# Two products of zeros behind each key part on TensorE

## The chip, the core and the metric

The kernel runs on one core of a Trainium2 chip. TensorE (PE in the profile) multiplies matrices into PSUM, VectorE (DVE) and ScalarE (ACT) work element by element, GpSimd (POOL) issues the indirect gathers here, and SyncE (SP) issues plain loads and stores. Each engine runs its own list of instructions, and semaphores join the lists. The metric is the device time of one execution in microseconds, smaller being better; the kernel before has a median of 4766.72 us over three runs (4763.8 to 4802.59).

## The reference, cut to what matters

`x` is 6250 nodes of 256 numbers, and a graph has 200,000 edges sorted by target. The output adds three branches: a graph attention layer over the edges, an attention of second order between the nodes without a softmax (the mix), and, behind both, a mixture of eight experts.

```python
xn = _layernorm(x)
x = x + gnn(xn, src, dst) + mix(xn[None])[0]      # stage 1 to 3 of the kernel
x = x + ffn(_layernorm(x)[None])[0]               # stage 4

# mix, for each of 8 heads, with k and q normalised, D = 32, vN = [1, v] / N
kv_mod = einsum('bhni,bhnj,bhne->bhije', kn, kn, vN)   # second order
kv     = einsum('bhnd,bhne->bhde', kn, vN)             # first order
y = 0.5 * einsum('bhni,bhnj,bhije->bhne', qn, qn, kv_mod) + scale**2 * einsum('bhnd,bhde->bhne', qn, kv) + scale**4 * vsum
```

## The kernel before, in words

Stage 1 normalises and projects the nodes, with the edges sorted beside it on DVE. Stage 3 works through the edges in 440 steps of 512, as 110 laps of four steps, and does the mix beside them. Stage 4 holds the experts.

One edge step `k` goes through every engine. POOL gathers 4 times 128 rows of the projected table (line 760), into one of four slots of `G`; before it fills a slot again it waits until step `k - 3`, by the wait `gw_done, k.n - 3`, has been weighed. DVE makes one-hot matrices of the targets (`one_hot`, line 1342), adds up the scores (`scores`, lines 1354 to 1357), weighs the gathered rows (`weigh`, line 1363) and adds the result to the node sums (`add`, line 1374). ACT copies the transposed one-hot out of PSUM (`copy_oht`, line 964) and takes the exponentials (line 972). PE transposes the one-hot (`transpose_oh`, line 1766), sums the weighed rows (`sum_rows`, line 1790) and fetches the row scores (`row_scores`, lines 1777 and 1780).

The mix takes its two halves beside these steps. In the first 52 laps, the key stretch, the pairs of heads are taken in turn: 13 laps for each of four pairs, 49 tiles of nodes in each. DVE makes the products of the keys of a tile (`features`, lines 1383 to 1386), and PE adds the tile up in `kv_part` (line 1799), into banks 5 and 6, which stay open for the whole pair. In the next 49 laps, the query stretch, PE transposes the features of the queries into banks 3 to 5 (`ft_part`, line 1824) and multiplies them (`y_part`, lines 1832 and 1835).

The order on PE is written out by hand in `lap`. For each step it is: transposes of step `k + 2`, `sum_rows(k)`, `row_scores(k + 2)`, and then what `extra` holds, which is one `kv_part` in the key stretch. PE takes its instructions in this order. `row_scores` waits for ACT's copy, the transposes wait for DVE's one-hot, and `sum_rows` waits for DVE's weighed rows. `open_kv` (line 1758) is a product of zeros that opens banks 5 and 6 once for each pair.

Of the kernel before, what the change touches and what calls it, by code (L numbers as in the profile page):

```python
# [24 lines left out]
P = 128  # L25
# [115 lines left out]
def _build(nc, t, ctx):  # L141
    def sb(name, shape, dt=F32):
        return ctx.enter_context(nc.sbuf_tensor(name, shape, dt))
# [26 lines left out]
    zero_b = sb("zero_b", [P, P], BF16)  # L170
# [143 lines left out]
    pbank = [ctx.enter_context(nc.psum_tensor(f"bank{i}", [P, 512], F32)) for i in range(8)]  # L314
# [1367 lines left out]
    def _(pe):  # L1682
# [3 lines left out]
        for m in range(2):  # L1686
            for c in range(2):
                ins = pe.matmul(pbank[0][:, m * 2 * GH:(m + 1) * 2 * GH], wt[:, c, m * P:(m + 1) * P], a_blk[:, c, :],
                                start=(c == 0), stop=(c == 1))
# [103 lines left out]
        def kv_part(pair, j, s):  # L1793

            pe.wait_ge(feat_done, 3 * (NT * pair + 4 * j + s + 1))
            for hh in range(2):
                v1 = unit_in[:, s, 2 * XD + hh * V1:2 * XD + (hh + 1) * V1]
                for bnk, f in ((5, feat[:, s % 2, hh, :]), (6, feat_tail[:, s % 2, hh, :])):
                    ins = pe.matmul(pbank[bnk][HEAD2 * hh:HEAD2 * hh + V1, 0:MAIN if bnk == 5 else HEAD2], v1, f,  # L1799
                                    start=False, stop=False, skip_group_check=True)  # L1800
            ins.then_inc(kv_parts, 1)

        def kv_turn(pair):

            pe.wait_ge(kvt_copied, pair + 1)
            if pair:
                pe.wait_ge(kvc_copied, 2 * pair)
            for c in range(4):
                ins = pe.transpose(pbank[7][:, c * P:(c + 1) * P], kvT[:, c * P:(c + 1) * P], ident[:])
            ins.then_inc(kvc_made, 1)  # L1810
            pe.wait_ge(kvc_copied, 2 * pair + 1)

            pe.transpose(pbank[7][:, 0:P], kvT[:, MAIN:MAIN + 2 * HEAD2], ident[:]).then_inc(kvc_made, 1)
# [69 lines left out]
        for pair in range(PAIRS):  # L1883
            l0 = pair * KL
            open_kv()
            lap(l0, lambda s: kv_part(pair, 0, s))
            with pe.Fori(1, KL - 1) as j:
                lap(j + l0, lambda s: kv_part(pair, j, s))
            lap(l0 + KL - 1, lambda s: kv_part(pair, KL - 1, s) if s == 0 else None)
            kv_turn(pair)  # L1890
# [150 lines left out]
```

## Time and profile before

| | us |
|---|---|
| median of three runs | 4766.72 |
| lowest and highest run | 4763.8 and 4802.59 |
| the profiled execution, its time | 4786.3 |
| its span, first to last instruction | 4784.4 |
| PE, DVE, POOL, ACT busy | 3531.9, 2685.2, 2609.6, 1363.6 |

The page shows where time is busy, not what sets the end. The rows below go stretch by stretch. In a timeline, a bracket at the end of a row is the idle time of the engine before the row, and what ended it; "issue" is a wait for nothing that the profile shows, and "remote" a semaphore whose writer it could not name. PEclk is the granted clock of TensorE as a share of full speed: its two levels are 1.2 and 2.4 GHz, so 0.84 is a mix of the two. Ends of matmuls are modelled, so starts are the safer numbers.

### The profile page before, as it was taken

To read this page: it belongs to the slowest core of one execution; us is meant where nothing else is said; L and a number is where in the kernel's file an instruction comes from. 1 tells how busy PE (TensorE), PEld (TensorE's weight loads), DVE (VectorE), ACT (ScalarE), POOL (GpSimd) and SP (SyncE) were. 2 spreads that over 40 slices of the span, in tenths; PEclk is the share of its full clock that TensorE was granted. 3 is DMA by queue.
4 is the path that set the end of the run, shared out by engine and by line. 5 is a ranking of instruction groups with operands and counts; after the bars stand their busy time and mean duration, and the time that the engine had idled before them with its cause. 6 is when DMAs were issued, how large, how long until landed. Compare 5 with 4: busy or idle time off the path is not lost.

```text
span 4784.4 us, 85878 instructions
## 1 busy us (share of the span) xinstructions
PE 3531.9 (74%) x24677; PEld 2541.1 (53%) x24677; DVE 2685.2 (56%) x5936; ACT 1363.6 (29%) x4294; POOL 2609.6 (55%) x2666
## 2 busy tenths in 40 slices
PE   5888557777686767788888888898866337477674
PEld 2333234545454544577767777777754226366564
DVE  8888956666575666555555555555544544233112
ACT  3666411111111111133333333333321013133221
POOL 4566466778877677765555665566666020320232
PEclk7667678888887888899999999999987658799898
DMA  2222133443433433422222222222323124365465
GB/s 63 77 77 79 63 86 90 111 124 99 145 95 93 132 93 93 138 80 80 79 79 81 81 81 79 80 82 82 82 80 85 62 97 147 128 194 166 146 221 167
DMA packets 300552, 492.43 MB, mean 103 GB/s; under 512 B 76192, under 2 KB 215262, under 8 KB 300184
## 3 DMA queue, kind: packets, MB, share of 16 engines
q0 software_dynamic: 94960, 262.48, 19.6%
q1 hardware_dynamic: 198460, 222.19, 14.9%
q10 hardware_dynamic: 7020, 6.40, 0.5%
q8 instruction: 54, 0.88, 0.1%
q14 instruction: 58, 0.48, 0.0%
HBM read 393.60 MB, written 97.27 MB: 103 GB/s over the span
## 4 chain that ended last, share of the span: by engine, by line
PE 23%; another core or an unknown queue 12%; issue 8%; ACT 4%; DMA 4%; DVE 3%; ACTq 2%; POOL 1%; SPq 1%; DVEq 0%; POOLq 0%
PE bank L1835 4%; DMA room<-xs_dram 3%; PE bank L1973 3%; PE bank L1790 3%; PE bank L1766 2%; PE bank L1985 2%; PE bank L1824 2%; ACTq L961 1%; ACT room L1011 1%; ACT OHT L964 1%; PE bank L1832 1%; PE bank L1931 1%; PE bank L1780 1%; PE bank L1919 1%
## 5 line engine op out<-in xcount | busy, mean ns | idle before, releaser
L760 POOL DMA_INDIRECT room<-table,room x1760 | 1911.8, 1086 | 1002.7 <-DVE room L1363 494.6
L1790 PE MATMUL bank<-room 128*128 128x260 f32 x3520 | 960.7, 418 | 51.3 <-issue 26.5
L1363 DVE TENSOR_TENSOR room<-room 128x1024 f32<-128x1024 f32 x440 | 539.0, 1225 | 745.7 <-ACT room L972 588.9
L1790 PEld LDWEIGHTS bank<-room 128*128 128x128 f32 x3520 | 699.3, 209 | 194.9 <-issue 62.7
L964 ACT ACTIVATE OHT<-bank 128x512 bf16<-128x512 f32 x440 | 262.7, 597 | 1719.6 <-remote 992.9
L1383 DVE TENSOR_TENSOR room<-room 128x1024 f32<-128x1024 f32 x392 | 477.6, 1218 | 0.0
L1766 PE MATMUL bank<-ident,room 128*128 128x128 f32 x1760 | 331.2, 315 | 88.5 <-issue 45.3
L1711 PE MATMUL bank<-room 128*128 128x264 f32 (+1 forms) x588 | 310.1, 669 | 67.1 <-issue 35.6
L1641 DVE TENSOR_TENSOR room<-bank,room 128x256 f32<-128x256 f32 x119 | 50.6, 425 | 544.8 <-PE bank L1985 423.8
L1835 PE MATMUL bank<-room,kvm 128*33 128x128 f32 x3136 | 353.3, 307 | 0.6 <-issue 0.4
L1777 PE MATMUL bank<-neg_big,ones_b 1*128 1x32 bf16 x440 | 82.2, 187 | 345.6 <-ACTq L966 253.2
L1354 DVE TENSOR_TENSOR room<-bank,room 128x16 f32<-128x16 f32 x440 | 75.4, 171 | 463.9 <-remote 267.4
L1777 PEld LDWEIGHTS bank<-neg_big,ones_b 1*128 1x128 bf16 x440 | 40.4, 92 | 513.0 <-ACTq L966 262.0
L1342 DVE TENSOR_TENSOR room<-iota_f,row_step 128x512 f32<-128x512 f32 x440 | 308.4, 701 | 0.5 <-DVE room L1332 0.2
L1835 PEld LDWEIGHTS bank<-room,kvm 128*33 128x33 f32 x3136 | 279.5, 123 | 47.2 <-issue 10.0
L1766 PEld LDWEIGHTS bank<-ident,room 128*128 128x128 f32 x1760 | 211.1, 156 | 159.7 <-issue 111.2
L1973 PE MATMUL bank<-room 128*128 128x128 f32 x1904 | 259.6, 292 | 26.9 <-issue 26.9
L1011 ACT ACTIVATE room<-bank 128x512 f32<-128x512 f32 (+1 forms) x588 | 256.6, 490 | 59.2 <-remote 45.4
L1973 PEld LDWEIGHTS bank<-room 128*128 128x128 f32 x1904 | 248.8, 210 | 27.1 <-issue 27.0
L1799 PE MATMUL bank<-room 128*33 128x512 f32 (+1 forms) x1568 | 262.6, 460 | 0.0
L1780 PE MATMUL bank<-rowt,OHT 128*128 128x8 bf16 x7040 | 246.9, 167 | 0.1
L1711 PEld LDWEIGHTS bank<-room 128*128 128x128 f32 x588 | 137.5, 258 | 199.8 <-issue 143.7
(278 smaller groups left out, 5088.8 us busy)
## 6 DMA issues: line engine op xcount, KB each, us to landing
room<-in_W1x SPq DMA_DIRECT2D x119, 514.0 KB
room<-table,room POOLq DMA_INDIRECT x1760
kv_dram<-room SPq DMA_DIRECT2D x49, 324.0 KB, 2.2
room<-kv_dram SPq DMA_DIRECT2D x196, 81.0 KB
room<-xs_dram SPq DMA_DIRECT2D x119, 128.0 KB
y_dram<-room SPq DMA_DIRECT2D x119, 128.0 KB
xs_dram<-room SPq DMA_DIRECT2D x10, 1408.0 KB
q_dram<-room SPq DMA_DIRECT2D x49, 192.0 KB, 1.9
```

Source lines behind the costliest of these rows:

```text
L760: pool.indirect_dma_start(G[:, k.slot, u, :], None, table, bass.IndirectOffsetOnAxis(ap=ixbuf[:, k.slot, u:u + 1].bitcast(I32), axis=0)).t ...
L964: o.mark(act.activation(OHT[:, s, :, :].rearrange("p u n -> p (u n)"), pbank[0][:, :], ACT.Copy))
L1011: act.activation(featT[:, s % 2, lo:lo + w, :].rearrange("p c n -> p (c n)"), pbank[3 + j][:, 0:w * P], ACT.Copy).then_inc(ft_copied, 1)
L1342: dve.tensor_tensor(OH[:, s, :, :], iota_f[:].unsqueeze(1).to_broadcast([P, U, P]), row_step[:, bass.ds(k.n, 1), :].rearrange("p a u -> p ...
L1363: dve.tensor_tensor(Gw[:, h, :, 0:C].rearrange("p u (h d) -> p u h d", h=GH), G[:, s, :, 0:C].rearrange("p u (h d) -> p u h d", h=GH), ove ...
L1383: dve.tensor_tensor(f.rearrange("p h (d i) -> p h d i", i=MD), over(x, [[XD, 2], [0, h], [1, MD]]), over(x, [[XD, 2], [1, h], [1, MD]]), A ...
L1711: ins = pe.matmul(out, xnT[:, s, c, :], w[:, c, :], start=(c == 0), stop=(c == 1 and bias is None))
L1766: ins = pe.transpose(pbank[0][:, u * P:(u + 1) * P], OH[:, s, u, :], ident[:])
L1780: ins = pe.matmul(out[:, u * w:(u + 1) * w], OHT[:, s, u, :], rowt[:, s, j * w:(j + 1) * w], start=False, stop=(j == 3), skip_group_check= ...
L1790: ins = pe.matmul(pbank[1 + h][:, 0:TW], OH[:, s, u, :], Gw[:, h, u, :], start=(u == 0), stop=(u == U - 1))
L1835: ins = pe.matmul(out[HEAD2 * hh:HEAD2 * hh + V1, :], kvm[:, 2 * s + hh, c, :], featT[:, s % 2, hh * FCH + c, :], start=False, stop=(c == ...
L1973: ins = pe.matmul(pbank[4 + n % 2][:, c * P:(c + 1) * P], w1_t[:, s, kc * HID + c * P:kc * HID + (c + 1) * P], xT_t[:, n % 2, kc, :], star ...
```

## The change

At the end of `kv_part`, behind the increment of `kv_parts`, PE gets two more products: 128 columns of bf16 zeros as weights, 512 columns of the same zeros as the moving side, written to the whole of bank 3. Nothing reads them, nothing waits for them and they signal nothing. `kv_part` is called 196 times, so these are 392 products.

```diff
@@ kv_part
                     ins = pe.matmul(pbank[bnk][HEAD2 * hh:HEAD2 * hh + V1, 0:MAIN if bnk == 5 else HEAD2], v1, f,
                                     start=False, stop=False, skip_group_check=True)
             ins.then_inc(kv_parts, 1)
+            for _ in range(2):
+                pe.matmul(pbank[3][:, :], zero_b[:], zero_b[:].unsqueeze(1).to_broadcast([P, 4, P]), start=True, stop=True, skip_group_check=True)
```

On PE, in the first lap of a pair, this is the order before: row scores (1777, 1780), the key part (1799), the next transposes (1766) and sums (1790).

```order
64 L1777 MATMUL bank<-neg_big,ones_b 128x32
65 L1780 MATMUL bank<-rowt,OHT 128x8 x16
66 L1799 MATMUL bank<-room 33x512
67 L1799 MATMUL bank<-room 33x64
68 L1799 MATMUL bank<-room 33x512
69 L1799 MATMUL bank<-room 33x64
70 L1766 MATMUL bank<-ident,room 128x128 x4
71 L1790 MATMUL bank<-room 128x260 x4
```

And this is the same place with the change, with the waits of each row.

```order
93 L1777 MATMUL bank<-neg_big,ones_b 128x32 [waits z_done,oht_copied]
94 L1780 MATMUL bank<-rowt,OHT 128x8 x16
95 L1799 MATMUL bank<-room 33x512 [waits feat_done]
96 L1799 MATMUL bank<-room 33x64
97 L1799 MATMUL bank<-room 33x512
98 L1799 MATMUL bank<-room 33x64
99 L1803 MATMUL bank<-zero_b 128x512 x2
100 L1766 MATMUL bank<-ident,room 128x128 [waits oht_copied,oh_done]
101 L1766 MATMUL bank<-ident,room 128x128 x3
102 L1790 MATMUL bank<-room 128x260 [waits gw_done]
```

The products of zeros (line 1803) have no wait of their own. They stand ahead of the wait of the transposes for `oh_done`, the wait of the sums for `gw_done`, and the wait of the next row scores for `oht_copied`. Nothing moves on the other engines.

## Rows read from the trace of the kernel before

**Rows 1.** The page: span, busy time of the engines, granted clock by slices.

```profile
span 4784.4 us, 85878 instructions
PE 3531.9 (74%) x24677; PEld 2541.1 (53%) x24677; DVE 2685.2 (56%) x5936; ACT 1363.6 (29%) x4294; POOL 2609.6 (55%) x2666
...
PEclk7667678888887888899999999999987658799898
```

**Rows 2.** Stretches: busy us (instructions) by engine, clock; quiet, disturbed, key, query.

```profile
1057.00:1255.00 198.00, 156.70 (x1209) 101.12 (x1206) 132.08 (x322) 33.48 (x97) 163.34 (x161) 0.90 0.38 100
1456.00:1968.00 512.00, 370.70 (x2826) 242.59 (x2825) 311.71 (x758) 79.88 (x231) 362.39 (x382) 0.82 0.38 107
640.00:1968.00 1328.00, 980.51 (x7494) 641.33 (x7495) 833.38 (x2031) 214.47 (x621) 995.39 (x1022) 0.84 0.39 109
2061.00:3500.00 1439.00, 1265.04 (x11037) 1023.58 (x11037) 809.68 (x1974) 517.92 (x1322) 861.70 (x940) 0.94 0.29 80
```

**Rows 3.** Stretches of POOL's gathers alone, line 760: busy us (count), clock.

```profile
1057.00:1255.00 198.00, 154.55 (x129) 0.90 0.38 100
1456.00:1968.00 512.00, 339.05 (x306) 0.82 0.38 107
640.00:1968.00 1328.00, 931.88 (x818) 0.84 0.39 109
```

**Rows 4.** POOL's gathers from 640 to 1968 us: idle before them, by releaser.

```profile
  issue: 213.2, 768
  DVE room L1363: 112.5, 25
```

**Rows 5.** Waits of the quiet stretch, 1057 to 1255 us: total, times, longest.

```profile
PE bank L1766 <- DVE room L1342: 23.4, 14, 2.0
...
PE bank L1766 <- issue: 9.0, 6, 2.0
...
PE bank L1777 <- issue: 0.6, 1, 0.6
```

**Rows 6.** Waits of the disturbed stretch, 1456 to 1968 us.

```profile
ACT OHT L964 <- remote: 235.2, 29, 16.5
...
PE bank L1777 <- ACTq L966: 91.8, 18, 11.7
...
POOL room L760 <- DVE room L1363: 68.9, 15, 6.4
```

**Rows 7.** PE in order of time, 723 to 746 us: start, us, line, idle before.

```profile
723.99 1.17 PE L1799 MATMUL bank<-room 128*33 128x512 f32 x8
725.09 0.66 PE L1766 MATMUL bank<-ident,room 128*128 128x128 f32 x4
...
728.04 1.17 PE L1799 MATMUL bank<-room 128*33 128x512 f32 x8
...
732.09 1.17 PE L1799 MATMUL bank<-room 128*33 128x512 f32 x8
...
742.77 0.20 PE L1777 MATMUL bank<-neg_big,ones_b 1*128 1x32 bf16 x1 [7.17 <-ACTq L966]
742.91 0.58 PE L1780 MATMUL bank<-rowt,OHT 128*128 128x8 bf16 x16
743.43 2.14 PE L1799 MATMUL bank<-room 128*33 128x512 f32 x8
745.50 0.90 PE L1766 MATMUL bank<-ident,room 128*128 128x128 f32 x3
```

**Rows 8.** The next key part, and the last step of PE without idle.

```profile
749.11 1.10 PE L1799 MATMUL bank<-room 128*33 128x512 f32 x5
1956.10 1.17 PE L1799 MATMUL bank<-room 128*33 128x512 f32 x8
...
1960.15 1.06 PE L1799 MATMUL bank<-room 128*33 128x512 f32 x4
```

**Rows 9.** The opening products of zeros at 1318 us, and their mean.

```profile
1318.12 0.69 PE L1758 MATMUL bank<-zero_b 128*128 128x512 bf16 x2
1318.62 1.09 PE L1766 MATMUL bank<-ident,room 128*128 128x128 f32 x4
...
L1758 PE MATMUL bank<-zero_b 128*128 128x512 bf16 x4 | 2.5, 622 | 0.0
```

**Rows 10.** One stall, 1480 to 1489 us, all engines in order of time.

```profile
1480.81 3.57 PE L1790 MATMUL bank<-room 128*128 128x260 f32 x8 [0.85 <-issue]
...
1488.12 0.60 ACT L964 ACTIVATE OHT<-bank 128x512 bf16<-128x512 f32 x1 [13.99 <-remote]
1488.89 0.20 PE L1777 MATMUL bank<-neg_big,ones_b 1*128 1x32 bf16 x1 [4.52 <-ACTq L966]
```

## The prediction, made before the changed kernel ran

> **What bounds the kernel now.** I began with the page. No engine is busy throughout, and TensorE's granted clock is lowest in the first half [rows 1]. The change touches only the key stretch, about 640 to 1968 us, so I cut that out with the view of stretches. PE is busy 980.5 of 1328 us there at a granted clock of 0.84, and POOL 995.4 us [rows 2].
>
> PE looks close to the bound, but POOL is closer. Its own fixed pauses between gathers, which the profile calls issue, add 213.2 us. It waits for DVE's weighed rows only 25 times, 112.5 us in all [rows 4]. So 1208.6 of 1328 us are POOL at work, and lateness of PE, ACT or DVE reaches the end through those 112.5 us and hardly otherwise. I take this as the centre of the argument: **a longer PE step costs only what it adds to POOL's waits, and a faster PE can give back only what it takes from them.**
>
> The stretch is not even. From 1057 to 1255 us it is quiet: 129 gathers, four to a step, are 32.25 steps of 6.14 us. From 1456 to 1968 us it is disturbed: 306 gathers, 6.69 us a step. The mean over the stretch is 818 gathers, 204.5 steps of 6.49 us [rows 3]. In the quiet part PE hardly waits for the row scores (0.6 us in all) but waits 23.4 and 9.0 us in front of the transposes of line 1766, about 1.0 us a step [rows 5]. In the disturbed part the idle time is elsewhere: ACT's copy waits 235.2 us for a signal whose writer the profile can't name, PE waits behind it 18 times, 91.8 us, and POOL waits 68.9 us of its 112.5 [rows 6]. One such stall shows the order: PE's sums start at 1480.81, ACT comes free of 13.99 us at 1488.12, and only then PE's row scores run [rows 10].
>
> After a stall PE runs without idle. At the full clock its key parts then start at 723.99, 728.04 and 732.09, so a step takes 4.05 us. At the half clock one step takes 5.68 us, from 743.43 to 749.11, its later half already at the full clock [rows 7, 8]. I followed PE from each key part to the next. Of 195 such steps, 105 have under 0.45 us of idle PE, the last of them at 1956.10 [rows 8]. Of the 105, 78 have the full clock where the key part ends and 27 the half clock. The other 90 steps have idle time behind the key part.
>
> **The change, part by part.** It adds 392 products and nothing else: no wait, no signal, no DMA, and no row on another engine moves.
>
> *Price of one product.* No product of 512 bf16 columns of zeros stands alone in the trace at the full clock. The nearest row is the key part: four records of 512 and four of 64 columns, 2304 columns, take 1.10 us at the full clock (723.99 to 725.09) and 2.07 us at the half clock (743.43 to 745.50) [rows 7]. That gives 0.24 and 0.46 us for 512 columns. The opening products of zeros, 512 and 64 columns at the half clock, take 0.50 us from start to start, so 0.44 us for 512 [rows 9]. I take 0.49 us for a pair at full and 0.90 us at half clock. The lower end is 0, where PE would have waited anyway. The upper end is two modelled durations of 0.622 us, 1.24 us a pair, which I don't take since starts are what the next instruction sees.
>
> *Where PE waits anyway.* In the 90 steps with idle time the pair stands right ahead of the wait that it fills, the transposes' for the one-hot, or ahead of the two later waits of the step. In the quiet part the wait there is 1.0 us a step against 0.49 us. I cost these at nothing. If that cover were gone, they would cost 90 times 0.49, 44 us.
>
> *Where PE has no idle time.* 78 times 0.49 is 38 us, and 27 times 0.90 is 24 us: 62 us more on PE. Behind the pair on PE's queue are the transposes, the sums and the next row scores; ACT's copy, DVE's scores and weighing, and POOL's slot wait for them in that order. But these steps are PE catching up with POOL, which is up to four slots ahead. At 4.05 us a step against POOL's 6.14 a lead of four steps is used up in 4 / (1 - 4.05/6.14) = 11.8 steps, and with 0.49 us more in 4 / (1 - 4.54/6.14) = 15.4. POOL waits 25 times in 204.5 steps, every 8.2 steps. So the next stall often comes before PE has caught up, finds POOL's slots fuller, and POOL waits earlier. Part of the 62 us gets through; the bounds are 0 and 62, and I take half, 31 us, since 8.2 lies between none and the 15.4 steps of a full catching up.
>
> *The clock.* PE is backlogged and at the half clock in 27 steps. The clock fell there while PE waited, as with the 7.17 us ahead of 742.77, and rose while it worked without idle [rows 7]. The new products are not issued in that wait, which comes three groups of instructions later, and where PE has no idle time they replace waiting work rather than emptiness. So I cost a change of the clock at nothing, and keep a gain as a rival. In the quiet part they do fill idle time, and the clock may read above 0.90 there, but POOL sets the pace.
>
> The sum is 31 us on the profiled execution's 4786.3, which gives 4817. That execution is 19.6 us above the median of the runs, and I move the result by as much: **4798 us**.
>
> **The rivals.** *The clock stays up (faster).* If the added work kept the clock at full level, the 27 steps would take 4.05 instead of 5.68 us, 44 us of PE time. More matters if fewer late steps let the disturbed part go over to the quiet pace: 204.5 steps at 6.14 instead of 6.49 us are 72 us less, and the median would be 4695. It decides where a stall no longer costs a slow catching up. For it speaks that quiet and disturbed laps do the same work, and that their clocks differ, 0.90 and 0.82 [rows 2]. Against it: the long waits are there before the clock falls, and are for ACT's copy [rows 6, 10]. I give it 0.2, of which 0.17 is over 1% (47 us).
>
> The Trainium skill, page "TensorE: Matmul & The Clock Gate", section "What's actually happening", says that the array's clock is throttled by default and that recent activity releases the throttle. By that rule, zeros for the sake of activity would work for the kernel, and the trace agrees in direction: the key stretch reads 0.84 with PE busy 74% of it, the query stretch 0.94 with PE busy 88% [rows 2]. The sum by the rule is that of this rival.
>
> *All of it gets through, and the disturbance spreads (slower).* PE is made the bound by 62 us, which gives 4829. If in addition the quiet laps lose their slack and go at the disturbed 6.69 us a step, 204.5 times 0.20 is 41 us more, 4870. It decides where the 1.0 us ahead of the transposes no longer covers the pair, that is at the half clock with 0.90 us and a late one-hot. For it: 105 of 195 steps have no slack. Against it: POOL waits only 112.5 us now. I give 0.3.
>
> *Nothing gets through.* POOL hides all of it and the time stays at 4767, apart from the 39 us by which the runs shown differ. I count this with the forecast, 0.5 together.
>
> *The change doesn't do what it says.* The 392 products could fail to raise activity, since the operands are zeros; then only their cost is left, which is the forecast again.
>
> **How the numbers follow.** The forecast's own range is 0 to 62 us above the median, 4767 to 4829. The range to hold 8 in 10 takes in the slower rival to 4865 and most of the faster one, down to 4710. Same is within 1% of the median, 4719 to 4814, about what a measurement of this kernel can tell from no change. Faster by over 1%: 0.17. Within 1%: the forecast with most of its range and the weak ends of both rivals, 0.53. Slower by over 1%: 0.30.
>
> **What would show it.** Line 1803 with 392 products at about 0.24 us from start to start would confirm the price. POOL's waits for line 1363 should grow from 112.5 to 130 to 160 us, and its pauses should stay near 213. In a quiet part the wait ahead of line 1766 should shrink from 1.0 to about 0.5 us a step, with the step still 6.14 us. Steps of PE without idle should go from 4.05 to 4.5 us. A granted clock well above 0.84 in the key stretch together with POOL waits under 80 us would show the first rival; an absence of quiet parts the second. What would make the forecast wrong is that the stalls depend on something that the products touch and that I can't see: ACT's wait has no named writer. Time outside the key stretch should not move, and if it does, none of the above explains it.

## The result, and the profile after

The changed kernel takes 4820.83 us (median of 34 runs, 4777.52 to 4851.93), the kernel before 4785.62 us (median of 34 runs on the same chips). The ratio is 1.0065 with a 95% interval of 1.0048 to 1.0083, which makes 31 us slower (23 to 40), within 1%; the two medians are 35 us apart. Here and below, the us of a ratio are worked out from it and the median of the kernel before in the same group of runs.

The profiled run of the changed kernel, 4850.62 us, was a slow one, 30 us above that median, so the rows below are shown for it and, where a size matters, for a second profiled run of the same code that was not slow, *change again* (4843.44 us, 10 us above its own median of 4832.98). The two lie 64 and 57 us above the profiled run of the kernel before (4786.3), which is more than the medians do. So single profiles are read here for where the time goes, not for how much.

The page of the changed kernel, its span, engines and granted clock by slices:

```profile
span 4848.8 us, 86662 instructions
...
PE 3609.3 (74%) x25069; PEld 2582.7 (53%) x25069; DVE 2690.2 (55%) x5936; ACT 1365.6 (28%) x4294; POOL 2576.1 (53%) x2666
...
PEclk7666578888888888899999999999987658799897
```

Against [rows 1] PE has 392 matmuls more and 77 us more of busy time. POOL has the same 2666 instructions and 33 us less, and the clock's low slices are still low.

The new products, in the view of one line (shortest/median/longest ns, first and last start) and in the groups by line (busy, mean ns, idle before). The transposes of line 1766 stand below them. All 392 products have this one shape; the x196 at the end of the first row counts a sample of them:

```profile
L1803 PE MATMUL bank<-zero_b x392: 377/389/634, 650.8 to 2040.3; 128*128 128x512 bf16 x196
...
L1803 PE MATMUL bank<-zero_b 128*128 128x512 bf16 x392 | 141.3, 446 | 3.7 <-issue 3.6
L1766 PE MATMUL bank<-ident,room 128*128 128x128 f32 x836 | 153.1, 312 | 19.6 <-issue 12.4 <-DVE room L1342 6.4 <-DVEq L1466 0.7
```

One step of PE at the full clock, in order of time (start, us, line), and a pair at the half clock:

```profile
1727.44 1.17 PE L1799 MATMUL bank<-room 128*33 128x512 f32 x8
1728.54 0.61 PE L1803 MATMUL bank<-zero_b 128*128 128x512 bf16 x2
1728.99 0.60 PE L1766 MATMUL bank<-ident,room 128*128 128x128 f32 x4
...
1731.88 1.17 PE L1799 MATMUL bank<-room 128*33 128x512 f32 x8
...
710.83 1.03 PE L1803 MATMUL bank<-zero_b 128*128 128x512 bf16 x2
711.65 1.06 PE L1766 MATMUL bank<-ident,room 128*128 128x128 f32 x4
```

From the start of the pair to the start of the transposes is 0.45 us at the full clock (1728.54 to 1728.99) and 0.82 us at the half clock (710.83 to 711.65). The step from key part to key part is 4.44 us (1727.44 to 1731.88), where [rows 7] has 4.05. So the pair adds 0.39 us to a step without idle, a little under its own 0.45, because the rest of the step is 0.06 us shorter: 2.89 us from 1728.99 to 1731.88, where [rows 7] has 2.95 from 725.09 to 728.04.

POOL's gathers in the key stretch (about 640 to 2050 us now, since it is longer), idle before them by releaser. The first two rows are the changed kernel's, the last two those of *change again*:

```profile
  issue: 218.4, 759
  DVE room L1363: 212.4, 61
...
  issue: 216.8, 768
  DVE room L1363: 201.7, 52
```

The fixed pauses stay where [rows 4] has them (213.2). The waits for DVE's weighed rows go from 112.5 us in 25 waits to 212.4 in 61 and 201.7 in 52. That is where the time goes. The counts of single profiles scatter, but they do not mix: the four kernels below that cost little or nothing (the kernel before, one with a lead of three, and two with products of 8 columns) have 95 to 139 us of these waits, and the six with products of 512 columns and all of POOL's gathers have 152 to 225 us.

Some of the time comes back, as the next two rows show: POOL's gathers alone, busy us (count), clock. The first is *change again* over the key stretch, the second the changed kernel in the longest regular piece that I found in it:

```profile
644.00:2050.00 1406.00, 917.63 (x840) 0.86 0.38 107
...
1441.00:1664.00 223.00, 135.93 (x129) 0.86 0.33 89
```

A gather takes 917.63 / 840 = 1.092 us; in [rows 3] it takes 931.88 / 818 = 1.139. Over the 832 gathers of 208 steps that is 39 us less. The key stretch, from the start of its first line 1363 to that of the first one behind it, is 1360.0 us before and 1413.8 in *change again*, 53.8 us more; POOL's waits are 89.2 us more (201.7 less 112.5), the gathers 39 us less, together 50. Outside the key stretch these two profiles differ by 3.4 us (span 4784.4 and 4841.6, less the key stretches). How close that is owes something to luck: the second kernel with products of 8 columns below has a key stretch 24 us longer than the kernel before and a rest 22 us shorter.

The second row is the other news. Before, 129 gathers in 198 us made a quiet part of 6.14 us a step. Now the longest regular piece holds 129 gathers in 223 us, 6.91 us a step, at a clock of 0.86. PE no longer waits ahead of line 1766 there, and waits behind ACT's copy instead:

```profile
PE bank L1777 <- ACTq L966: 50.8, 14, 5.7
```

Counting laps of four steps that take 24.2 to 25.1 us, the pace of the quiet part, there were 12 before, and there are 3 in the changed kernel and 2 in *change again*. But this count does not follow the time: the kernels with products of 8 columns have 5 and 4 such laps and lose little or nothing, and one with the zeros and a shorter lead of POOL has 12 and is 35 us slower.

### The profile page after: what moved, and what is told of

It reads as the page before. It is cut to its first block, busy times and chain, and to the rows that moved or that the text cites. A ratio compares the mean times of both kernels' runs of the same rounds, so it can differ in the third digit from the quotient of the medians.

```text
span 4848.8 us, 86662 instructions
## 1 busy us (share of the span) xinstructions
PE 3609.3 (74%) x25069; PEld 2582.7 (53%) x25069; DVE 2690.2 (55%) x5936; ACT 1365.6 (28%) x4294; POOL 2576.1 (53%) x2666
## 4 chain that ended last, share of the span: by engine, by line
PE 24%; another core or an unknown queue 14%; issue 9%; ACT 4%; DMA 4%; DVE 4%; ACTq 2%; SPq 1%; POOL 1%; DVEq 0%; POOLq 0%
PE bank L1837 4%; DMA room<-xs_dram 3%; PE bank L1790 3%; PE bank L1975 3%; PE bank L1766 3%; PE bank L1987 2%; PE bank L1826 2%; ACTq L961 2%; ACT room L1011 1%; ACT OHT L964 1%; PE bank L1834 1%; PE bank L1780 1%; PE bank L1933 1%; PE bank L1858 1%
## 5 line engine op out<-in xcount | busy, mean ns | idle before, releaser
L760 POOL DMA_INDIRECT room<-table,room x1760 | 1887.7, 1073 | 1090.5 <-DVE room L1363 591.2
L1790 PE MATMUL bank<-room 128*128 128x260 f32 x3520 | 936.3, 410 | 35.9 <-issue 22.5
L1790 PEld LDWEIGHTS bank<-room 128*128 128x128 f32 x3520 | 688.4, 207 | 158.3 <-issue 44.6
L1766 PE MATMUL bank<-ident,room 128*128 128x128 f32 x1760 | 323.6, 313 | 28.1 <-issue 13.8
L1766 PEld LDWEIGHTS bank<-ident,room 128*128 128x128 f32 x1760 | 233.0, 159 | 134.9 <-issue 88.6
L1975 PEld LDWEIGHTS bank<-room 128*128 128x128 f32 x1904 | 251.6, 212 | 20.7 <-issue 20.5
L1826 PE MATMUL bank<-ident,room 128*128 128x128 f32 x1764 | 243.0, 285 | 4.9 <-issue 3.1
```

What stands on the lines that cost most here:

```text
L760: pool.indirect_dma_start(G[:, k.slot, u, :], None, table, bass.IndirectOffsetOnAxis(ap=ixbuf[:, k.slot, u:u + 1].bitcast(I32), axis=0)).t ...
L1766: ins = pe.transpose(pbank[0][:, u * P:(u + 1) * P], OH[:, s, u, :], ident[:])
L1790: ins = pe.matmul(pbank[1 + h][:, 0:TW], OH[:, s, u, :], Gw[:, h, u, :], start=(u == 0), stop=(u == U - 1))
L1826: ins = pe.transpose(pbank[3 + j][:, x * P:(x + 1) * P], src, ident[:])
L1975: ins = pe.matmul(pbank[4 + n % 2][:, c * P:(c + 1) * P], w1_t[:, s, kc * HID + c * P:kc * HID + (c + 1) * P], xT_t[:, n % 2, kc, :], star ...
```

## The experiments

My theory going in was the forecast's: PE's time for the zeros reaches the end only through POOL's waits. Rivals were a cost of the added instructions themselves (whatever their columns), the place in PE's order where they stand, the clock, and POOL's lead of four slots, which sets when its gathers run beside the other engines' work. Ratios are to the kernel before, run in the same group of runs. The experiments form three groups, in which its median is 4776.01 us (first tiny run, four products, both kernels with a lead of three), 4858.77 us (the other place, the lead of two, the first two kernels with few gathers) and 4799.65 us (the rest), so absolute times compare only within a group.

**The columns or the instructions?** Two products of 8 columns in place of 512, run twice, and one and four products of 512:

```diff
-            for _ in range(2):
-                pe.matmul(pbank[3][:, :], zero_b[:], zero_b[:].unsqueeze(1)...
+            for _ in range(2):                        # e1_tiny, e10_tiny_again
+                pe.matmul(pbank[3][:, 0:8], zero_b[:], zero_b[:, 0:8], ...
+            for _ in range(1):                        # e12_one, 512 columns as before
+            for _ in range(4):                        # e2_four, 512 columns as before
```

Two of 8 columns, first time:

> The two products behind each key part keep their place and number but have 8 columns instead of 512. Theory (time on PE's list, part of which reaches POOL): the pair takes about 0.05 us instead of 0.49 to 0.90 us, so at most 105 x 0.06 = 6 us are added where PE has no idle time; the median stays within 8 us of the kernel before. Rival (it is the additional instructions, their weight loads or the longer instruction list, whatever their columns): the same 31 us slower as with 512 columns.

Measured: 1.0037, interval 1.0011 to 1.0063 (4787.42 us).

Two of 8 columns, second time:

> The two products of 8 columns again, because 1.0037 with an interval of 1.0011 to 1.0063 lies between both theories. Theory (columns cost): within 8 us of the kernel before, ratio under 1.002. Rival (instructions cost, or the longer list of instructions): as slow as the change beside it.

Measured: 1.0003, 0.9984 to 1.0022 (4798.68 us). The two intervals share 1.0011 to 1.0022, so 5 to 11 us for the instructions alone remain possible, and nothing at all by the second. The first lies between the theory's 8 us and the rival's 31.

Four of 512 columns:

> Four products of 512 columns instead of two. Theory (time on PE's list): PE's step without idle goes from 4.05 to about 4.95 us at the full clock, the added PE time there is 78 x 0.98 + 27 x 1.8 = 125 us or more, and half of it or more reaches POOL: 60 to 120 us slower than before, POOL's waits for weighed rows well over those of the kernel with two. Rival (the products keep the clock up): the granted clock of the key stretch rises well above 0.84 and the loss stays under 31 us. Rival (a change of state only, quiet laps lost once and for all): about 40 us slower, hardly more than with two.

Measured: 1.0116, 1.0072 to 1.016 (4829.88 us), 55 us (34 to 76). That is under the 60 to 120 us of the theory, and too wide to exclude the second rival's 40. PE's step without idle is 4.87 us.

The change once more, beside the second tiny run:

> The change itself, on the chip of its neighbours. Both theories: 23 to 40 us slower than before, ratio 1.005 to 1.008; it is the measure for the kernels with 8 columns and with one product.

Measured: 1.0076, 1.0047 to 1.0105 (4832.98 us), 36 us (23 to 50).

One of 512 columns:

> One product of 512 columns instead of two. Theory (time on PE's list): PE's step without idle 4.25 us against 4.05 and 4.44; 10 to 22 us slower than before, POOL's waits in the key stretch between those of none and of two. Rival (a switch to the disturbed state, whatever the amount): as slow as two products, 25 us or more.

Measured: 1.0053, 1.0034 to 1.0072 (4820.5 us), 25 us (16 to 35), with 21 us between the medians. PE's step is 4.22 us, as expected; the time reaches from the theory's range into the rival's and does not decide between them.

POOL's waits for line 1363 in the key stretch, in this order: tiny (first and second time), one, four products:

```profile
  DVE room L1363: 109.7, 29
...
  DVE room L1363: 139.0, 34
...
  DVE room L1363: 151.9, 38
...
  DVE room L1363: 190.6, 50
```

It is the columns that cost: the intervals of one, two and four products of 512 all lie above that of the second tiny run (the first tiny run's is wide and overlaps them). The price rises with their number in the order of the ratios, 25 us for one product, 31 and 36 for two, 55 for four, but the intervals of neighbours overlap, so one product and two are not told apart, nor two and four. POOL's waits rise from one product to two (151.9 to 201.7) and not from two to four (190.6), in one profile each, so they do not grade the three alone. The rival of a switch to disturbed laps, whatever the amount, does not fall by these times. What speaks against it is that the count of quiet laps did not follow the time (above), and the kernels paced by PE (below). The clock over 644 to 2050 us, in the view of stretches (busy us by engine, clock), for one, two (*change again*) and four products:

```profile
644.00:2050.00 1406.00, 1033.98 (x7920) 673.94 (x7920) 855.46 (x2088) 223.98 (x648) 1016.33 (x1063) 0.84 0.38 108
...
644.00:2050.00 1406.00, 1058.72 (x8012) 675.57 (x8013) 851.57 (x2065) 220.78 (x637) 981.24 (x1049) 0.86 0.38 107
...
644.00:2050.00 1406.00, 1127.22 (x8369) 701.22 (x8367) 847.40 (x2057) 218.41 (x633) 975.04 (x1044) 0.87 0.37 107
```

The granted clock reads 0.84, 0.86 and 0.87 as PE is given more zeros, and POOL gets less and less of its 1406 us as work (1016, 981, 975). The steps are small: over the same stretch the tiny kernels read 0.83, the kernel before 0.84, and the kernel with a lead of three, which has no zeros, 0.86. Whatever rise there is does not pay.

**The place.** The same pair between the transposes and the sums, where lines 1766 and 1790 meet:

```diff
+        def zeros(s=0):
+            for _ in range(2):
+                pe.matmul(pbank[3][:, :], zero_b[:], ...
...
-            lap(l0, lambda s: kv_part(pair, 0, s))
+            lap(l0, lambda s: kv_part(pair, 0, s), zeros)
```

> The same 392 products, but each pair between the transposes of the one-hot (line 1766) and the sums (line 1790) instead of behind the key part, so the transposes and ACT's copy don't wait for them. Theory (what counts is time on PE's list in steps without idle): as slow as the change, 25 to 40 us over the kernel before. Rival (what counts is that the one-hot reaches ACT later): within 10 us of the kernel before.

Measured: 1.0043, 1.0019 to 1.0068 (4881.63 us), 21 us; POOL's waits, as before by line:

```profile
  DVE room L1363: 224.6, 55
```

That is a little under the theory's 25 to 40 us, and the interval (9 to 33 us) overlaps that of the change and just touches the rival's 10 us. The place a little later in the step is not shown to matter; POOL's waits rise as with the change.

**Where PE sets the pace.** Three kernels in which POOL has little to do: from the second lap on it runs one gather of a step instead of four, so the sums use old rows in the places of the three that are left out. (The waits for the gathers' semaphore count fewer gathers to match; the cut below leaves them out.) Without zeros, with the change's zeros, and with two products of 8 columns:

```diff
-            for u in range(U):
+            for u in range(U if k.fixed() and k.lap == 0 else 1):
```

> The kernel before with three of the four gathers of a step left out from the second lap on (the sums then use old rows). Theory (stalls come from POOL's gathers holding back PE's signals, and POOL sets the pace): POOL never waits long ahead of anyone, ACT's unnamed waits of over 4 us all but disappear (62 in the key stretch before), and the key stretch goes at the pace of PE or DVE, 4.1 to 4.7 us a step, 850 to 980 us in all. Rival (the stalls come from PE, ACT and SyncE themselves): a similar number of such waits, and a key stretch over 1150 us.

> The same with the two products of zeros. Theory (price on PE's list 0.39 us at the full clock): where PE sets the pace, all of it shows, 196 x 0.39 = 76 us more in the key stretch than without zeros; where DVE sets it with up to 4.7 us a step, little of it does. Rival (the products give back by a higher clock what they cost): no difference or less time. In no case a difference beyond 90 us.

> Three of the four gathers of a step left out from the second lap on (the sums use old rows), with two products of 8 columns behind each key part. Theory (time on PE's list by columns): a regular lap takes 16.42 us as with few gathers and no zeros, or up to 0.3 us more (the kernels so far: 16.42 without, 17.75 with 512 columns). Rival (the additional instructions cost, whatever their columns): close to 17.75 us a lap.

Measured, one run each, the third in another group than the first two: 3885.74, 3943.05 and 3885.24 us. The stretch from 640 to 1500 us without zeros and with them, and then PE in order of time without zeros, with them, and with tiny ones:

```profile
640.00:1500.00 860.00, 842.41 (x7573) 580.52 (x7572) 821.49 (x2058) 217.84 (x631) 295.31 (x430) 0.99 0.27 79
640.00:1500.00 860.00, 844.30 (x7381) 569.39 (x7382) 777.32 (x1909) 201.05 (x582) 268.60 (x396) 0.99 0.24 68
...
1002.40 1.17 PE L1799 MATMUL bank<-room 128*33 128x512 f32 x8
1003.50 0.66 PE L1766 MATMUL bank<-ident,room 128*128 128x128 f32 x4
1006.51 1.17 PE L1799 MATMUL bank<-room 128*33 128x512 f32 x8
...
1001.99 1.17 PE L1799 MATMUL bank<-room 128*33 128x512 f32 x8
1003.09 0.60 PE L1803 MATMUL bank<-zero_b 128*128 128x512 bf16 x2
1003.53 0.60 PE L1766 MATMUL bank<-ident,room 128*128 128x128 f32 x4
1006.42 1.17 PE L1799 MATMUL bank<-room 128*33 128x512 f32 x8
...
1000.85 0.20 PE L1803 MATMUL bank<-zero_b 128*128 128x8 bf16 x2
1000.92 0.64 PE L1766 MATMUL bank<-ident,room 128*128 128x128 f32 x4
```

PE is busy 842 of 860 us, with the clock at 0.99 either way. A step is 4.11 us without zeros (1002.40 to 1006.51) and 4.43 with them. The usual lap of four steps is 16.42 us without, 17.75 with and 16.41 with tiny ones, so a pair costs 0.33 us a step and two tiny products nothing. Here hardly any slack hides the pair (18 of 860 us without zeros) and no clock is left to gain: the run is 57 us longer, its key stretch 71 us (863.2 to 933.9), and the rest of that one run 14 us shorter. The key stretch is within the theory's 850 to 980 us, and its 71 us near the 76 of the theory. That is what 392 products cost at the full clock where PE sets the pace. The change costs about half of it, so where POOL sets the pace part of it is hidden.

**POOL's lead.** POOL may run up to four slots ahead of the weighing: it starts step `k` when `gw_done` has counted `k - 3` weighed steps, that is when step `k - 4` is through, not step `k - 3` as the description of the kernel says. With a lead of three, without and with the zeros:

```diff
-            if k.after(4):
-                pool.wait_ge(gw_done, k.n - 3)
+            if k.after(3):
+                pool.wait_ge(gw_done, k.n - 2)
```

> The kernel before, without zeros, but POOL starts the gathers of a step only when the step three before it, not four before it, has been weighed; so it runs at most three steps ahead. Theory (a stall of PE's signals to ACT and DVE ends when POOL stops issuing gathers): stalls get shorter by about one POOL step of 5.2 us, POOL's waits get more but each shorter, and the total is within 30 us of the kernel before, on either side. Rival (stalls have nothing to do with POOL's gathers): stalls as long as before (up to 16 us), POOL idle for one step longer in each of some 25 stalls, 25 x 5.2 = 130 us slower.

Measured: 1.0003, 0.9976 to 1.003 (4774.82 us). The rival's 130 us do not come.

> The changed kernel with the same limit of three steps. Theory (the lead that POOL keeps is what absorbs PE's longer step): with less lead more of the added PE time reaches POOL, so the distance to the same kernel without zeros is over 31 us, up to 62. Rival (the loss is that of quiet laps, which the limit does not touch): a distance of about 31 us or less.

Measured: 1.0073, 1.0046 to 1.0101 (4810.96 us), 35 us (22 to 48), which fits the theory's 31 to 62 and the rival's 31 alike. And a lead of two in the key stretch alone, without zeros (`gather(k, lead)`; the loop over the laps is cut in two, lead 2 in the key laps and 4 behind them):

```diff
+        with pool.Fori(1, LAPS_K) as i:
+            for s in range(4):
+                gather(At(i, s, 4), 2)
```

> The kernel before, without zeros, with POOL held to two steps ahead of the weighing instead of four, in the key stretch alone. Theory (POOL running ahead in bursts of 4.7 us a step is what stalls PE's signals; in quiet laps it is not over two steps ahead): more laps of 24.2 to 25.1 us than the 12 of the kernel before and the 22 with a limit of three, POOL's waits under 100 us, 10 to 70 us faster. Rival (the lead only covers stalls of another origin): POOL idles about two steps longer in each of some 25 stalls, 100 to 250 us slower.

Measured: 1.0068, 1.0044 to 1.0091 (4889.28 us), 33 us. POOL's waits for the weighing, lead three, lead three with zeros, lead two (where the line's number is 1366):

```profile
  DVE room L1363: 95.4, 28
...
  DVE room L1363: 178.6, 52
...
  DVE room L1366: 239.9, 63
```

From the lead of three I had one profile with 22 quiet laps where the kernel before has 12, and read it as a sign that a shorter lead keeps the laps quiet. The lead of two speaks against that: 5 quiet laps, 239.9 us of waits, 33 us slower, though also far less than the rival's 100 to 250. The lead of three costs nothing by itself, and within their intervals the zeros cost as much under it. What POOL's lead does to the stalls stays open. No kernel here beats both: the lead of three ties with the kernel before.

## Why the prediction was right, and where its steps missed

*The bound, and the sum.* The forecast was 31 us more than the kernel before, and 31 and 36 us were measured. POOL's waits for line 1363 carry it and its pauses do not move. The profiles show no move outside the key stretch beyond the 22 us by which that rest scatters. That the figure came out so close is in part luck: the reason given for the half in the sum is not borne out by any run, and two terms were off in opposite directions, some 90 us more waits where the forecast had about 30, and 39 us less work of POOL where it had none.

*The absolute figure, 4798 against 4820.83.* The step that missed is the last of the sum, "I move the result by as much". The profiled execution stood 19.6 us above the median of three runs, and I took those three for the kernel's time. Over 34 runs its median is 4785.62 us, where the profiled execution (4786.3) stands. Left unmoved, the sum was 4817.

*The price of a pair.* Taken as 0.49 and 0.90 us, measured as 0.45 and 0.82 from start to start, and 0.39 in the step (4.05 to 4.44, where I expected 4.5). The key part's rows were a good guide, about a tenth too high.

*The 90 steps with idle PE, "I cost these at nothing".* This step failed as it was put. Steps with idle are as many as before (88 in *change again*, against 90), so idle time is left in as many. But "the step still 6.14 us" in a quiet part did not hold, nor the 0.5 us of wait that was to be left ahead of line 1766: the longest regular piece runs at 6.91 us a step with no such wait, and PE waits 50.8 us behind ACT's copy there. From 640 to 2045 us the waits ahead of line 1766 fall from 80.9 us to 14.2 in *change again*, while the second tiny run keeps 56.4. The quiet laps fall from 12 to 2 or 3, which looks like the second rival's "absence of quiet parts" inside the forecast's time; but as the tiny kernels lose quiet laps too, that the zeros end them is not shown, and the rival's 41 us did not come on top.

*POOL's waits, 130 to 160 us.* They measured 212.4 and 201.7: the term was mis-sized, some 90 us more instead of some 30. I had counted POOL's work as fixed. It is not; in these kernels a gather was shorter where POOL waited more, as the quiet part (154.55 / 129 = 1.198 us) and the disturbed one (339.05 / 306 = 1.108) of [rows 3] already showed. Waiting alone does not set it: with few gathers POOL waits ahead of nearly every one, and one still takes 1.125 us. Why was not tested.

*Half of it gets through.* In *change again* 63 steps without idle have the full clock where the key part ends and 44 the half clock; I had 78 and 27. At the measured prices, 63 times 0.45 and 44 times 0.82 are 64 us on PE, and 36 measured is 0.56 of it. So the half was right in size. Its reasoning, how many steps a lead of four lasts, was not tested by the lead of two or three and is not shown. The share need not be a constant. In *one*, 84 and 24 such steps make 84 × 0.225 + 24 × 0.41 = 29 us, of which 25 (16 to 35) arrive; in *four*, 91 and 35 make 91 × 0.9 + 35 × 1.64 = 139 us, of which 55 (34 to 76) arrive. The counts are from one profile each.

*The clock, costed at nothing.* No gain came, and the rival that lives on it fell. The granted clock of the key stretch rose to 0.85 and 0.86, and with four products to 0.87, while POOL's waits went up, where that rival wanted them under 80 us. Steps at the half clock without idle became more, 27 to 44; the tiny runs have 23 and 26. What that added was not taken apart from the price of the pair. The Trainium skill, "TensorE: Matmul & The Clock Gate", section "What's actually happening", says that recent activity releases the throttle. The traces agree in direction (0.84 to 0.87 from one product to four), by little more than kernels without zeros differ (0.83 to 0.86). And more zeros were not the way to a high clock here: with few gathers it reads 0.99 without one product of zeros.

*That the change does something other than it says.* Products of 8 columns cost nothing that the second run or the kernels paced by PE show, so it is the columns. The first tiny run's 1.0037 stays unexplained beside the second's 1.0003.

*What stays open.* Which mechanism makes ACT's copy wait. What the runs show is that it comes with the gathers (last section); what passes between them was not tried. Nor do its unnamed waits follow the zeros: from 640 to 2045 us they are 504.1 us before, 543.7 and 585.9 with tiny products, 638.2 and 620.6 with two of 512 columns, and 533.7 with four.

## What to carry to other kernels

Filling an engine that has idle time in almost half of its steps is not free when the same engine catches up without idle in the others; price the added work in those steps, and expect a share of it at the end. Size the share by what the pacing engine waits for, and do not count that engine's own work as fixed: here a gather went from 1.139 to 1.092 us. And take the base from more than three runs before moving a forecast by 20 us.

## What the runs showed of the hardware

The copy of ACT at line 964 waits for a writer that the profile can't name, up to 16.5 us at a time and 235.2 us in the disturbed part of the kernel before [rows 6]. In one such stall the copy starts over 7 us after PE has gone on to the sums behind the transposes that it copies [rows 10]. The waits for that copy, in the key stretch of the kernel before (640 to 1968 us), in that of the changed kernel, and in the kernel with one gather of four and no zeros, 640 to 1500 us (total, times, longest):

```profile
ACT OHT L964 <- remote: 493.0, 73, 16.5
...
ACT OHT L964 <- remote: 642.4, 86, 14.8
...
ACT OHT L964 <- remote: 13.9, 3, 6.9
```

With three gathers of four left out, and nothing else changed, these waits fall from 493.0 us in 1328 us to 13.9 in 860, and the clock goes from 0.84 to 0.99. So in this kernel the late signals come with POOL's gathers, and the low clock is seen where the late signals are. Leaving gathers out also takes traffic away (109 to 79 GB/s) and makes PE the engine that sets the pace, and which of these ends the waits is not shown, nor that the gathers delay the signal itself and not the data behind it.
